# A graph network layer pair: SyncE's steps without the wait for a scatter pair

**Profiler page.** One profiled execution on the slowest core, in us unless ns is written; L12 is line 12 of the kernel. 1 busy time (PEld: TensorE's weight loads), 2 busy tenths in 40 slices (PEclk: granted clock), 3 DMA queues, 4 the chain that ended last, 5 costly groups with the idle time before them and its releaser, 6 DMA issues.

```text
span 1609.2 us, 27599 instructions
## 1 busy us (share of the span) xinstructions
PE 1095.6 (68%) x6364; PEld 860.2 (53%) x6364; DVE 940.5 (58%) x4422; ACT 823.0 (51%) x2009; POOL 1168.0 (73%) x991
## 2 busy tenths in 40 slices
PE   3400899888834988888643666656656529999997
PEld 2300677666623766666432555545555517777775
DVE  2300688766613756565523755555555509999997
ACT  1300677555522766666412533333333308989887
POOL 6772578888877777776766878778778856666665
PEclk9755899999976999999956967777776759999998
DMA  7999877666664989888754444444433347888885
GB/s 287 414 418 423 209 161 151 139 143 147 129 153 102 241 198 221 198 209 205 166 118 84 96 87 91 88 91 85 89 86 69 53 105 250 280 277 274 282 270 200
DMA packets 222431, 293.31 MB, mean 182 GB/s; under 512 B 25537, under 2 KB 147275, under 8 KB 218763
## 3 DMA queue, kind: packets, MB, share of 16 engines
q1 hardware_dynamic: 162762, 233.59, 44.3%
q0 software_dynamic: 59584, 58.86, 23.0%
HBM read 135.87 MB, written 156.47 MB: 182 GB/s over the span
## 4 chain that ended last, share of the span: by engine, by line
POOL 36%; issue 21%; PE 13%; DVE 12%; DMA 11%; SPq 6%; ACT 1%; DVEq 0%; POOLq 0%; ACTq 0%
POOL sums_a_a L508 12%; POOL sums_a L508 8%; SPq L325 5%; POOL table_y L554 5%; POOL x_dst L492 5%; DVE st L790 4%; DMA sums_a_a<-U,to_a 4%; PE bY L1089 4%; DVE x_src L781 3%; POOL x_src L476 3%; POOL a_dst L484 3%; DMA xt<-in_x 3%; PE bH L1075 2%; DVE mv L799 2%; PE bU L1111 2%
## 5 line engine op out<-in xcount | busy, mean ns | idle before, releaser
L508 POOL DMA_INDIRECT sums_a_a<-U,to_a x196 | 322.5, 1645 | 142.3 <-DMA sums_a_a<-U,to_a 54.4
L1129 PE MATMUL bE<-ident,agg 128*128 128x128 f32 x196 | 49.6, 342 | 262.3 <-DVE agg L901 262.3
L1129 PEld LDWEIGHTS bE<-ident,agg 128*128 128x128 f32 x196 | 24.2, 160 | 304.2 <-DVE agg L901 277.7
L508 POOL DMA_INDIRECT sums_a<-U,to_a x98 | 161.6, 1649 | 30.0 <-issue 28.9
L606 ACT ACTIVATE yd<-yd,nm,rs 128x128 f32<-128x128 f32 x391 | 160.1, 484 | 0.0
L576 POOL TENSOR_TENSOR x_src<-x_src,c2r 128x512 f32<-128x512 f32 x98 | 147.9, 1509 | 13.2 <-PE bT L1224 13.2
L1089 PE MATMUL bY<-wos,x1T 128*128 128x128 f32 (+1 forms) x782 | 156.1, 282 | 1.4 <-DVE yd L781 1.4
L1089 PE MATMUL bY<-wos,x2T 128*128 128x128 f32 (+1 forms) x782 | 155.7, 282 | 0.0
L1089 PEld LDWEIGHTS bY<-wos,x1T 128*128 128x128 f32 (+1 forms) x782 | 127.8, 199 | 29.2 <-issue 29.2
L1068 PEld LDWEIGHTS bT<-ident,xt 128*128 128x128 f32 x391 | 50.2, 145 | 172.2 <-DMA xt<-in_x 114.9
L1068 PE MATMUL bT<-ident,xt 128*128 128x128 f32 x391 | 60.7, 279 | 118.7 <-DMA xt<-in_x 118.7
(11 more groups left out here) (104 smaller groups left out, 3096.2 us busy)
## 6 DMA issues: line engine op xcount, KB each, us to landing
sums_a_a<-x_src SPq DMA_DIRECT2D x28, 1848.0 KB, 47.9
sums_a<-zeros SPq DMA_DIRECT2D x49, 512.0 KB, 5.3
xt<-in_x SPq DMA_DIRECT2D x97, 256.0 KB, 3.1
table_y<-yd SPq DMA_DIRECT2D x97, 256.0 KB
x_src<-table_y SPq DMA_DIRECT2D x97, 256.0 KB, 3.0
x_src<-sums_a SPq DMA_DIRECT2D x97, 256.0 KB, 3.3
out<-x_src SPq DMA_DIRECT2D x97, 256.0 KB
rb<-src_as_float SPq DMA_DIRECT2D x98, 128.0 KB, 4.1
```

What stands on the lines that cost most here:

```text
L508: pool.indirect_dma_start(out=A2 if ph == 2 else C_units, out_offset=rows_of(index, 2 * s.k + c), in_=UU[s.slot][:, c, 0:D] if ph == 2 els ...
```

**Starting point.**

| what | value |
|---|---|
| time, median of 3 | 1608.1 us (1603.17 to 1613.98) |
| profiled execution: time, span | 1611.12 us, 1609.2 us |
| busy share: PE, DVE, ACT, POOL | 68%, 58%, 51%, 73% |
| 284 to 495 us, late part of the first edge stage: PE, POOL busy | 145.97, 169.31 us of 211 |
| 495 to 690 us, second edge stage: PE, POOL busy; DMA share | 163.72, 144.90 us of 195; 0.84 |
| GpSimd waiting for a scatter to land, 285 to 495 us | 3.3 us, 2 times |
| GpSimd waiting for a scatter to land, 495 to 875 us | 43.7 us, 29 times |

**Computes.**

```python
# layer 0 (mean aggregation with self loops, twice)
x1 = relu(mean_agg(x)  @ W1 + b1)
x2 = relu(mean_agg(x1) @ W2 + b2)
x  = layernorm(x + concat([x1, x2]) @ Wout + bout)
# layer 1
agg = segment_sum(relu(x[src] + edge_attr), dst)
x  = layernorm(x + relu(((1 + eps) * x + agg) @ V1 + c1) @ V2 + c2)
```

**Change tried.** One line goes: SyncE's step in the first two edge stages (`ph` 0 and 1) no longer waits until the scatter that last used the step's slot, that of seven pairs before, has landed. The other waits of the step, in the functions it calls, stay: an x load waits for the residual of the group that had its buffer, a y store for the finished group, an index row for the comparison that read its buffer.

```diff
                 def step(s, ph=ph):
-                    wait(sp, added[s.slot], 32 * (R * ph + s.lap))
                     if ph == 1:
                         lagging(zeros_a2, s, 0, G)
                     if g := dense_of(ph, s):
                         dense_step(g)
                     lagging(next_rb, s, -L, G)
```

**Predicted.** GpSimd's scatter pairs, 6.57 us each, were taken to bound the first edge stage, not SyncE. 0 us there and at most a few us either way in the second gave 1608 - 1 = 1607 us, between 1592 and 1620.

**Effect.** New time over old: 1.0075, so slower.

| | before | after |
|---|---|---|
| time, median of 8 runs each | 1609.78 us (1603.17 to 1613.98) | 1620.64 us (1616.08 to 1626.64) |
| ratio, 95% interval | | 1.0075 (1.0056 to 1.0093) |
| profiled execution: time, span | 1611.12, 1609.2 us | 1618.89, 1617.0 us |
| start of the last scatter pair of the first edge stage | 493.63 us | 509.32 us |

A forecast was written before the change was run, and what follows sets the result against it.

The forecast's parts named there:

- SyncE is held, and no engine waits for SyncE: First edge stage, 165 to 495 us: SyncE idles 152.9 us before x loads, but scatter pairs follow each other on GpSimd alone.
- 0 us on the path from the first stage: Whole kernel: first edge stage gives 0 us, second at most a few us either way, 1608 - 1 = 1607 us.
- The second stage hardly moves: Second edge stage: the wait cost SyncE only 12.0 us against 207.2 behind the residual; zero fills nearly keep their times.
- The strongest way to slower, 47 us: First edge stage: shifted transfers lengthen scatter landings, 1.5 us on 31 pairs, 1655 us; slower by over 1% had chance 0.09.
- the outcome held likeliest: Whole kernel: time within 1% of before, chance 0.80.

**Why the prediction was wrong.**

**The main cause.** Without the wait, SyncE runs about one step ahead, and its 256 KB y store and 128 KB index row leave 2.5 and 2.9 us after the start of a scatter pair, in the midst of it. They lengthen the landing of the second scatter from 3.4 us at most (382.56 us, its start, to 385.95 us, when the x load that it released started) to 4.8 to 4.9 us. The second scatter's own time, the two gathers and the issue hide some 4.2 us of it: before, the next pair started 387.06 - 382.56 = 4.50 us after the second scatter, and about 0.27 us of that is issue behind a landing. What is left over GpSimd waits, on the mean 0.64 us (7.18 against 6.54 us) in each of 18 pairs that were measured, 11.5 of the 15.7 us by which the last pair of the first edge stage starts later. It was shown by holding back just these two transfers in the kernel before, with SyncE's wait in place: 1629.2 us, a ratio of 1.0141, and where they fell on the places of the change, the landing took at most 4.8 and 4.9 us, again as long as in the change. Held back alone, the y store (at 1.6 us) gave 1.0008 and the index row 1.0026 or 1.0037, a third to a half of the change's 1.0075. With the wait gone in the second edge stage only, the kernel took 1609.47 us, within the uncertainty of before.

**"SyncE is held, and no engine waits for SyncE."** Right for the x loads: from 170 to 495 us no engine of the kernel before waited for one. After the change SyncE met its next limits, residual and finished y group. But that the pairs of the whole stretch from 165 us on follow each other on GpSimd alone was misread: up to 278 us the chain of the kernel before runs through TensorE's dense groups, and only from 282 us on through GpSimd.

**The sum, "0 us on the path from the first stage".** This is the step that failed; in its place the runs showed 0.64 us in each of 18 pairs, and 15.7 us up to the last pair of the stage. The sum counted whom the transfers feed and left out whom they meet. The wait had a second effect that the sum did not ask for: it released SyncE on the landing that also released GpSimd, so that the burst was ahead of the next scatters each time. That GpSimd waited only 3.3 us for landings was true of this place of the burst alone: there the landing had 0.8 us to spare (4.2 against 3.4 us), and the new place took 1.4 to 1.5.

**The second stage hardly moves.** Right: SyncE's wait for the residual there went from 207.2 to 204.4 us, GpSimd's for landings from 43.7 to 40.4 us, and with the wait gone there alone the time was 1.0011 of before (0.9995 to 1.0027).

**The strongest way to slower, 47 us.** Its mechanism is the measured one: transfers on another part of the period lengthen the landings until the gathers no longer hide them. It was priced at 1.5 us on 31 pairs and thought unlikely. Its size was borrowed from the second stage, where each step has 512 KB of zero fill beside the same three transfers; here it was 0.64 us. It struck fewer pairs as well. Up to the 9th, which starts at 228.50 us after the change and at 228.89 us before, nothing was lost, and the chain ran through TensorE. The nine pairs from there to the 18th took 3.9 us longer (63.87 against 59.98 us). From the 36th on no index row is left to load, and the 37th to the 40th took 6.44 to 6.56 us. So 1655 us was far too much and 1607 us too little. That the loss stayed within 1%, the outcome held likeliest, was luck: the reason given for it, that the first stage loses nothing, was wrong.

The Trainium skill states on the page "DMA: Bandwidth & Descriptors", section "Issuing engines are not separate DMA queues", that transfers issued by different engines end on the same DMA engines and interleave there. The trace agrees so far as the landing of GpSimd's scatter grew from 3.4 us at most to 4.8 to 4.9 us beside SyncE's transfers.

**What to carry to other kernels.**

A wait that feeds nobody may still be what spaces transfers. Before it is taken out, look in the timeline at where the transfers behind it lie within the period of the loop that sets the end, and where they would lie without it; then ask how much of the longest landing is hidden, not only how long is waited for it. If the wait must go, tie the bulk transfers to another event that keeps them clear of the landing.

**What was not expected.**

- From the 18th pair to the 36th two transfers do what neither does alone: 0.02 and 0.11 us a pair for the index row late, none for the y store, 0.64 and more for both. That fits what the gathers hide, some 4.2 us: with the row alone late the x load that a landing releases started, at the median, 4.3 or 4.1 us after the second scatter, with both late 5.1 us, before 3.4 us. A y store alone at exactly 2.5 us was not run, and it stays open whether the index row suffers behind the y store or both load the DMA engines together.
- In the nine pairs from the 9th to the 18th the row alone late lost 2.9 and 4.2 us, about as much as the change with 3.9 us. The same pairs were up to 1.5 us slower than before in runs that kept the old place of the transfers. Why the row alone does harm there was not traced.
- With both held back the kernel took 1629.2 us, more than the change with 1620.64 us. In the profiled executions 3.5 us of that lie in the first edge stage, where the two transfers come later than in the change; the rest was not traced.
- It is not the mean load. From 284 to 420 us the DMA engines were less busy after the change (share 0.62 against 0.68, 131 against 139 GB/s), and the landings longer all the same. In the lines below, of before and then of after, the DMA share and the rate stand last:

```profile
284.00:420.00 136.00, 112.22 (x672) 83.47 (x671) 91.90 (x487) 77.61 (x187) 110.45 (x84) 1.00 0.68 139
```

```profile
284.00:420.00 136.00, 102.57 (x615) 76.15 (x614) 85.91 (x440) 71.31 (x171) 100.45 (x77) 1.00 0.62 131
```

- The second edge stage took 8.1 us less in the profiled execution after the change: from the last pair of the first stage to the first gather of the third 368.95 us before (493.63 to 862.58) and 360.83 after (509.32 to 870.15). This is why the spans differ by 7.8 us only, against 15.7 us at the last pair. In the six other profiles this stretch lies between 362.4 and 368.6 us, 364.2 with the wait gone there alone, so no part of it was traced to the change.
